# Moving every fifth tile of a four-expert final gating from VectorE to GpSimd

## Chip, cores and metric

One core of one Trainium2 chip runs the whole program. The metric is the device time of one execution in microseconds, as the median of several runs.

## The reference

The last stage of a graph network over 3125 nodes with 256 features mixes four experts. Each node takes its two best experts, and their results are added to `x`:

```python
topk_s, topk_i = jax.lax.top_k(scores, TOP_K)      # scores: (1, 3125, 4), TOP_K = 2
w = jax.nn.softmax(topk_s, axis=-1)
out = jnp.zeros_like(x)
for ei in range(NUM_EXPERTS):                      # 4
    g = jnp.where(topk_i == ei, w, 0.0).sum(-1)
    hh = jax.nn.gelu(x @ W1[ei] + b1[ei], approximate=False)
    out = out + g[..., None] * (hh @ W2[ei] + b2[ei])
# and the caller: x = x + out
```

`scores` comes from a graph attention over 32768 edges and self loops. Everything is float32.

## The kernel before

The nodes lie in 25 tiles (NT) of 128 rows, one node to a partition, and tiles are handled in five groups of five (OUT, U). The last stage first runs the four experts on TensorE, while GpSimd issues the 281 gathers of the attention; the experts' results stay in SBUF (three in `y`, the fourth over `S.xnT`). Then VectorE computes the attention with segmented scans, writes a table, GpSimd gathers one row for each node back from it (25 gathers), and VectorE works out the gates `S.gate1`. The last step is the gating: for each group of five tiles and each expert VectorE does one `scalar_tensor_tensor` for each tile, x = y * gate + x, on 128x256 float32, with a drain after each expert. It counts `tiled` up after each group, and SyncE then stores that group to the output, so that only the last group's store lies behind the arithmetic. TensorE, ScalarE and GpSimd have no work in this stretch.

Of the kernel before, what the change touches and what calls it, by code (L numbers as in the profile page):

```python
# [11 lines left out]
ALU = mybir.AluOpType  # L12
# [5 lines left out]
NT = -(-N // P)  # L18
NP = NT * P
D = 256  # L20
KD = D // P
U = 5
SLOTS = 4
OUT = NT // U
# [17 lines left out]
NE0, NE1 = 8, 4  # L42
# [688 lines left out]
def wait_for_event(pool, event, up_done, down_done):  # L731

    group, k = divmod(event - AHEAD, 2 * KH + U)
    if group < 0:
        return
    if k < 2 * KH:
        pool.wait_ge(up_done, group * 2 * KH + k + 1)
    else:
        pool.wait_ge(down_done, U + group * U + k - 2 * KH + 1)
# [489 lines left out]
def emit_gate_and_experts(nc, S, A, out):  # L1229
# [3 lines left out]
    sem = S.sem  # L1233
    gathered = [sem(f"gt_g{i}") for i in range(GRING)]
    drawn = [sem(f"gt_d{i}") for i in range(GRING)]
    unpacked, loaded, packed, turned, scanned, returned = (sem("gt_" + n) for n in ("unp", "in", "pack", "turn", "scan", "ret"))
    logit, expd, saved, kept = (sem("gt_" + n) for n in ("logit", "exp", "saved", "kept"))
    var_in, rooted, dz, de = (sem("gt_" + n) for n in ("var", "root", "dz", "de"))
    arrived1, arrived2, small, live1, live2 = (sem("f1_" + n) for n in ("w1", "w2", "small", "live1", "live2"))
# [5 lines left out]
    with ExitStack() as ctx:  # L1245
# [3 lines left out]
        y = sb("y", [P, (NE1 - 1) * NT * D], F32)  # L1249
# [21 lines left out]
        last_y = lambda t: S.xnT[:, :, t * P:(t + 1) * P]  # L1271
        halves = lambda a: a.rearrange("p (k n) -> p k n", k=KD)
# [16 lines left out]
        @block.sync  # L1289
        def _(sp):  # L1290
            def load(e):
                sp.dma_start(next1, W1[bass.ds(e, 1), :, :].rearrange("a (k p) h -> p (a k) h", p=P)).then_inc(arrived1, 16)

            def load2(e):
                sp.dma_start(next2, W2[bass.ds(e, 1), :, :].rearrange("a (k p) d -> p (a k) d", p=P)).then_inc(arrived2, 16)

            load(0)
            load2(0)
            with nc.allow_non_contiguous_dma(reason="biases, one element to a partition"):
                sp.dma_start(bias1[:], b1.rearrange("e (k p) -> p e k", p=P)).then_inc(small, 16)  # L1300
            sp.dma_start(b2_rows[:], b2.unsqueeze(0).to_broadcast([P, NE1, D])).then_inc(small, 16)
            with sp.Fori(1, NE1) as e:
                sp.wait_ge(live1, e)
                load(e)
                sp.wait_ge(live2, e)
                load2(e)
            for dst, name in ((b_gat, "b_gat"), (gamma, "ln_gamma"), (beta, "ln_beta")):
                sp.dma_start(dst[:], A[name].unsqueeze(0).to_broadcast([P, HW])).then_inc(loaded, 16)
            sp.wait_ge(kept, 1)
            sp.dma_start(S.gstate.rearrange("(p j) k -> p j k", p=P), land[:]).then_inc(saved, 16)  # L1310
            sp.wait_ge(saved, 16)
            x3 = S.x[:].rearrange("p (t d) -> p t d", d=D)
            rows = (NT - 1) * P
            for g in range(OUT):
                sp.wait_ge(tiled, g + 1)
                last = min((g + 1) * U, NT - 1)
                sp.dma_start(out[g * U * P:last * P, :].rearrange("(t p) d -> p t d", p=P), x3[:, g * U:last, :]).then_inc(done, 16)
            sp.dma_start(out[rows:N, :], x3[0:N - rows, NT - 1, :]).then_inc(done, 16)
            sp.wait_ge(done, 16 * (OUT + 1))

        @block.gpsimd
        def _(pool):
            pool.wait_ge(unpacked, 1)
            for j in range(J):
                turn, lane = divmod(j, GRING)
                if turn:
                    pool.wait_ge(gathered[lane], 16 * turn)
                wait_for_event(pool, j * NE1 * OUT * (PER + U) // J, up_done, down_done)
                pool.indirect_dma_start(land[:, j, :], None, S.table_gat,  # L1329
                                        bass.IndirectOffsetOnAxis(ap=source[:, j:j + 1], axis=0)).then_inc(gathered[lane], 16)  # L1330
            pool.wait_ge(saved, 16)
            for t in range(NT):
                turn, lane = divmod(t, GRING)
                if turn:
                    pool.wait_ge(drawn[lane], 16 * turn)
                pool.indirect_dma_start(sums[:, t, :], None, S.gstate,  # L1336
                                        bass.IndirectOffsetOnAxis(ap=S.gend[:, t:t + 1], axis=0)).then_inc(drawn[lane], 16)

        @block.vector
        def _(v):  # L1340
# [161 lines left out]
            v.drain()  # L1502
            nc.vector.tensor_tensor(S.gate1[:], first[:], second[:], ALU.add)
            v.drain()
            for g in range(OUT):
                for e in range(NE1):
                    for t in range(g * U, (g + 1) * U):
                        x_of = halves(S.x[:, t * D:(t + 1) * D])
                        y_of = last_y(t) if e == NE1 - 1 else halves(y[:, (e * NT + t) * D:(e * NT + t + 1) * D])
                        nc.vector.scalar_tensor_tensor(x_of, y_of, S.gate1[:, t, e:e + 1], x_of, ALU.mult, ALU.add)  # L1510
                    v.drain()  # L1511
                v.sem_inc(tiled, 1)
# [68 lines left out]
def build_kernel(nc, A, out):  # L1581
    with ExitStack() as ctx:
# [140 lines left out]
        with ExitStack() as stage:  # L1723
            S.xnT = sb("xnT1", [P, KD, NP], F32, stage)
            with ExitStack() as inner:
# [19 lines left out]
                with nc.Block() as block:  # L1745
# [11 lines left out]
                    def _(sp):  # L1757
                        sp.wait_ge(tabled, 1)
                        sp.dma_start(S.table_gat.rearrange("(t p) d -> p t d", p=P), S.gat_sb[:]).then_inc(stored, 16)
                        sp.wait_ge(stored, 16)  # L1760
            emit_gate_and_experts(nc, S, A, out)
        end_stage()

# [40 lines left out]
```

## Time and profile before

| | before |
|---|---|
| median of 3 runs (lowest to highest) | 3334.51 us (3331.74 to 3335.24) |
| time of the profiled execution | 3332.05 us |
| its span | 3330.3 us |
| gating on VectorE, in the timeline | 3280.06 to 3323.00 us |
| last store issued, end of the span | 3323.46 us, 3330.3 us |
| VectorE busy, 3281 to 3324 us | 40.42 of 43.00 us |
| GpSimd busy in the same stretch | 0.00 us |
| GpSimd `tensor_tensor`, 104x512 float32, at 126.69 us | 2.05 us |
| GpSimd `tensor_tensor`, 104x1024 float32, at 133.07 us | 2.70 us |
| GpSimd `tensor_scalar`, 104x1024 float32, at 136.00 us | 3.48 us |

The table's times inside the execution count from the start of the span. The last three rows are all that GpSimd does in this program in the kinds of operation that the change gives it; they come from an earlier stage, where VectorE was working too.

### The profile page before, as it was taken

The numbers are of one execution on the slowest core, as the hardware profiler recorded it, in microseconds if no ns is written. First come the engines' busy times: TensorE is split into PE (matmuls) and PEld (weight loads), VectorE is DVE, ScalarE is ACT, GpSimd is POOL, SyncE is SP. The second block draws the span as 40 slices with busy tenths as digits, with TensorE's granted clock in tenths as the row PEclk, the third lists the DMA queues.
The fourth block names the chain that finished last, engine by engine and source line by source line (L and its number), as shares of the span: only waits on it lengthen the run. The fifth ranks groups of instructions, "written<-read, shape, count | busy, mean of one in ns | idle before, by whom it ended". The sixth has DMA issues, their size and how long they took to land. (4 is left out here: it accounts for less than half of the span.)

```text
span 3330.3 us, 38404 instructions
## 1 busy us (share of the span) xinstructions
PE 2321.2 (70%) x10593; PEld 1799.9 (54%) x10594; DVE 1314.4 (39%) x2295; ACT 465.8 (14%) x1252; POOL 1872.2 (56%) x1858
## 2 busy tenths in 40 slices
PE   3319799766666556999999995666656636999700
PEld 3205499744444435777777775444444435777500
DVE  5784555643333343222222224333333252111366
ACT  0106400000000012222222221000000012222100
POOL 0200277577777742777777770777777504777511
PEclk9655555577777865999999997777777857999855
DMA  2102344233333321000000001333333201111011
GB/s 77 49 9 71 109 154 185 102 93 101 99 99 99 101 64 39 13 14 14 10 11 14 9 1 51 96 99 101 101 99 99 75 1 41 22 23 10 7 43 41
DMA packets 121592, 203.86 MB, mean 61 GB/s; under 512 B 55160, under 2 KB 81869, under 8 KB 119117
## 3 DMA queue, kind: packets, MB, share of 16 engines
q0 software_dynamic: 72256, 115.42, 14.0%
q1 hardware_dynamic: 49269, 87.74, 7.9%
q14 instruction: 49, 0.40, 0.0%
q8 instruction: 18, 0.29, 0.0%
HBM read 187.75 MB, written 15.28 MB: 61 GB/s over the span
## 5 line engine op out<-in xcount | busy, mean ns | idle before, releaser
L522 POOL DMA_INDIRECT a1rows<-table,k_esource x416 | 426.8, 1026 | 210.5 <-issue 113.6
L522 POOL DMA_INDIRECT a0rows<-table,k_src x416 | 431.2, 1037 | 149.1 <-issue 107.5
L594 PE MATMUL a1ps<-a1rows,a1w 128*128 x1024 | 344.4, 503 | 208.0 <-SPq L530 184.2
L594 PE MATMUL a0ps<-a0rows,a0w 128*128 x1024 | 340.4, 498 | 210.6 <-SPq L530 188.2
L992 POOL DMA_INDIRECT erecords<-k_rece x416 | 404.8, 973 | 141.4 <-issue 105.9
L594 PEld LDWEIGHTS a1ps<-a1rows,a1w 128*128 128x128 f32 x1024 | 250.6, 253 | 301.6 <-issue 254.9
L594 PEld LDWEIGHTS a0ps<-a0rows,a0w 128*128 128x128 f32 x1024 | 246.5, 249 | 304.1 <-issue 258.3
L992 POOL DMA_INDIRECT records<-k_recg x288 | 297.3, 1032 | 182.9 <-POOLq L898 84.5
L1329 POOL DMA_INDIRECT gt_land<-table_gat,gt_source x281 | 266.6, 949 | 232.3 <-DVEq L1358 143.5
L820 PE MATMUL f0up<-k_xnT,f0w 128*128 x1280 | 358.8, 439 | 15.5 <-DVE f0w L864 11.7
L830 PE MATMUL f0dn<-f0w,f0hid 128*128 128x256 f32 x1600 | 351.9, 379 | 0.0
L830 PEld LDWEIGHTS f0dn<-f0w,f0hid 128*128 128x128 f32 x1600 | 304.0, 190 | 41.3
L820 PEld LDWEIGHTS f0up<-k_xnT,f0w 128*128 128x128 f32 x1280 | 239.3, 191 | 128.3 <-ACT f0hid L852 15.4
L771 DVE SCALAR_TENSOR_TENSOR k_x<-f0dn,k_gate,k_x 128x256 f32 (+1 forms) x200 | 96.7, 484 | 425.0 <-PE f0dn L830 423.6
L852 ACT ACTIVATE f0hid<-f0up,f0b1now 128x384 f32<-128x384 f32 (+1 forms) x320 | 168.5, 527 | 451.0 <-PE f0up L820 450.7
L1556 PE MATMUL f1up<-k_xnT,gt_arena 128*128 x640 | 180.0, 440 | 16.1 <-DVE gt_arena L1373 15.3
L618 DVE TENSOR_TENSOR k_agg<-k_agg,a1ps 128x256 f32 x128 | 53.9, 421 | 338.2 <-PE a1ps L594 326.1
L618 DVE TENSOR_TENSOR a0acc<-a0acc,a0ps 128x257 f32 x128 | 54.1, 423 | 336.7 <-PE a0ps L594 324.6
L431 PEld LDWEIGHTS es_ps<-k_we_attn,es_ea 128*128 128x128 f32 x832 | 181.4, 333 | 3.3 <-issue 3.1
L431 PE MATMUL es_ps<-k_we_attn,es_ea 128*128 128x1 f32 x832 | 177.5, 349 | 0.0
L1566 PE MATMUL f1dn<-gt_arena 128*128 128x256 f32 x800 | 175.9, 379 | 0.0
L1566 PEld LDWEIGHTS f1dn<-gt_arena 128*128 128x128 f32 x800 | 152.0, 190 | 20.7
(438 smaller groups left out, 2569.5 us busy)
## 6 DMA issues: line engine op xcount, KB each, us to landing
es_ea<-in_eaT SPq DMA_DIRECT2D x16, 1664.0 KB, 6.6
es_lane<-lane_row SPq DMA_DIRECT2D x16, 832.0 KB, 8.0
so_rowl<-glane_row SPq DMA_DIRECT2D x32, 256.0 KB, 2.9
a0rows<-table,k_src POOLq DMA_INDIRECT x416, 2.8
erecords<-k_rece POOLq DMA_INDIRECT x416, 2.1
a1rows<-table,k_esource POOLq DMA_INDIRECT x416, 2.8
table<-k_tbl SPq DMA_DIRECT2D x10, 650.0 KB, 3.6
records<-k_recg POOLq DMA_INDIRECT x288, 2.1
```

Of the source, the lines that this page charges most:

```text
L431: nc.tensor.matmul(ps[i][:, 2, c:c + 1], ea[:, i, c * P:(c + 1) * P], S.we_attn[:, 0:1], start=True, stop=True).then_inc(step, 1)
L522: pool.indirect_dma_start(rows[:, (g + 1) % PLACES, i, :], None, table, bass.IndirectOffsetOnAxis(ap=source[:, c:c + 1], axis=0)).then_inc ...
L594: nc.tensor.matmul(ps[u][:, 0:width], w[:, u // 2, u % 2 * BG + i, :], rows[:, bass.ds(place, 1), i, 0:width].rearrange("p a w -> p (a w)" ...
L618: ins = nc.vector.tensor_tensor(part, part, ps[2 * b + k][:, 0:width], ALU.add)
L771: nc.vector.scalar_tensor_tensor(x_of(j), down[j][:, 0:D], gate_of(j), x_of(j), ALU.mult, ALU.add).then_inc(added, 1)
L820: ins = nc.tensor.matmul(up[q % 2][:, 0:size], w1[:, k, m * P:(m + 1) * P], S.xnT[:, k, bass.ds(g * (U * P) + a * P, size)], start=(k == 0 ...
L830: ins = nc.tensor.matmul(down[j][:, 0:D], hid[half][:, k, (j - a) * P:(j - a + 1) * P], w2[:, k, :], start=(k == 0), stop=(k == KH - 1))
L852: nc.scalar.activation(hid[half][:, m, :], up[q % 2][:, 0:(b - a) * P], ACT.Gelu, bias=bias_now[:, m:m + 1]).then_inc(hid_ready, 1)
L992: pool.indirect_dma_start(self.rec_dram, bass.IndirectOffsetOnAxis(ap=self.rec[:, c + 1, 0:1], axis=0), self.rec[:, c + 1, 1:R], None).the ...
L1329: pool.indirect_dma_start(land[:, j, :], None, S.table_gat, bass.IndirectOffsetOnAxis(ap=source[:, j:j + 1], axis=0)).then_inc(gathered[la ...
L1556: ins = nc.tensor.matmul(up[q % 2][:, 0:size], w1[:, k, m * P:(m + 1) * P], S.xnT[:, k, bass.ds(g * (U * P) + a * P, size)], start=(k == 0 ...
L1566: ins = nc.tensor.matmul(down[j][:, 0:D], hid[half][:, k, (j - a) * P:(j - a + 1) * P], w2[:, k, :], start=(k == 0), stop=(k == KH - 1))
```

## The change

For the last tile of each group (tiles 4, 9, 14, 19 and 24) GpSimd multiplies the four experts' results by their gates in place, and then adds them to `x` one after the other, with a drain behind each addition: 8 operations for a tile, 40 in all, each over 128x256 float32. VectorE keeps the other four tiles of each group, 80 operations in the place of 100, with the same drains. GpSimd waits for the gates (`gated`), and each store waits for `tiled` and for `pooled`.

```diff
+    gated, pooled = sem("gt_gated"), sem("gt_pooled")
...
                 sp.wait_ge(tiled, g + 1)
+                sp.wait_ge(pooled, g + 1)
...
+            pool.wait_ge(gated, 1)
+            for g in range(OUT):
+                t = g * U + U - 1
+                x_of = S.x[:, t * D:(t + 1) * D]
+                y_of = [y[:, (e * NT + t) * D:(e * NT + t + 1) * D] for e in range(NE1 - 1)] + [last_y(t)]
+                shape = lambda e: (lambda a: a) if e < NE1 - 1 else halves
+                for e in range(NE1):
+                    nc.gpsimd.tensor_scalar(y_of[e], y_of[e], S.gate1[:, t, e:e + 1], None, ALU.mult)
+                pool.drain()
+                for e in range(NE1):
+                    nc.gpsimd.tensor_tensor(shape(e)(x_of), shape(e)(x_of), y_of[e], ALU.add)
+                    pool.drain()
+                pool.sem_inc(pooled, 1)
...
             nc.vector.tensor_tensor(S.gate1[:], first[:], second[:], ALU.add)
             v.drain()
+            v.sem_inc(gated, 1)
             for g in range(OUT):
                 for e in range(NE1):
-                    for t in range(g * U, (g + 1) * U):
+                    for t in range(g * U, (g + 1) * U - 1):
```

## Rows read from the trace of the kernel before

**Rows 1.** Timeline, final gating: start us, us, engine, line, operation, operands, count.

```profile
3280.06 6.35 DVE L1510 SCALAR_TENSOR_TENSOR k_x<-gt_y,k_gate,k_x 128x256 f32<-128x256 f32 x15
```

**Rows 2.** Timeline, 118 to 136 us, VectorE and GpSimd both at work.

```profile
118.27 6.82 DVE L1093 TENSOR_TENSOR so_hott<-so_within,k_iota 128x6400 bf16<-128x6400 f32 x1
121.60 3.96 POOL L1066 CAST k_dstrow<-so_neari 104x512 f32<-104x512 int32 x1 [117.86 <-DMA so_neari<-in_dst_near]
...
133.07 2.70 POOL L1072 TENSOR_TENSOR k_away<-k_away 104x1024 f32<-104x1024 f32 x1
```

**Rows 3.** Timeline, 134 to 141 us: TensorE, each start released by a VectorE operation (L1103).

```profile
134.07 0.40 PE L1183 MATMUL so_psc<-so_hott,so_hotl 128*128 128x25 bf16 x8 [1.82 <-DVE so_hotl L1103]
...
136.90 0.40 PE L1183 MATMUL so_psc<-so_hott,so_hotl 128*128 128x25 bf16 x8 [2.44 <-DVE so_hotl L1103]
...
138.88 0.40 PE L1183 MATMUL so_psc<-so_hott,so_hotl 128*128 128x25 bf16 x8 [1.58 <-DVE so_hotl L1103]
...
140.01 0.39 PE L1183 MATMUL so_psc<-so_hott,so_hotl 128*128 128x25 bf16 x8 [0.74 <-DVE so_hotl L1103]
```

## The prediction
> In the last 50 us VectorE alone sets the end: it gates 100 tile results back to back in 42.9 us, 0.42 us each [rows 1], and only the last group's store follows. Taking 20 operations from it removes 20 x 0.42 + 0.2 = 8.6 us of that path, if the two engines can work side by side.
>
> The trace speaks against that. A GpSimd cast of 104x512, started during a two-input VectorE operation, lasted 3.96 us and ended 0.5 us after the VectorE operation did, as if it had been held until then [rows 2]. VectorE is held in turn: its L1103 operations (two SBUF inputs) released TensorE 1.13 us apart when GpSimd was idle, but 2.83 us apart while GpSimd's 1024-element tensor_tensor ran, and 1.98 us during its tensor_scalar [rows 2, 3]. So one GpSimd operation costs VectorE 1.7 us and 0.85 us there. The gating operations read two SBUF inputs as well. The Trainium skill ("SBUF — State Buffer", section "SBUF: two separate sides") says that such a VectorE operation and a GpSimd operation that reads SBUF exclude each other; this trace agrees with it.
>
> Scaled to 256 elements with a fixed part (by the same reading a 512-element tensor_tensor held VectorE for about 1.06 us, which makes 0.74 us at 256), I estimate 0.74 us for an addition and 0.4 us for a multiplication: 20 x 0.74 + 20 x 0.4 = 22.8 us. Net: 22.8 - 8.6 = +14.2 us. GpSimd's own chain, 40 operations that each also wait for one VectorE operation, is about 44 us, less than VectorE's 34.3 + 22.8 = 57 us, so VectorE still ends last.
>
> The strongest way to the other side: the engines overlap freely here and GpSimd keeps within 34 us, which gives 3326 us.
>
> I predict 3348 us, with 3333 to 3359 us as the range; faster by over 0.2% 0.11, within 0.2% 0.12, slower by over 0.2% 0.77.

## The result

The changed kernel takes 3342.21 us (median of 9 runs, 3337.08 to 3347.04) against 3331.74 us before, measured beside it (9 runs): the ratio is 1.0031, with a 95% interval of 1.0021 to 1.0041, or 7.0 to 13.7 us more. It is slower by over 0.2%, as forecast; the forecast was 3348 us.

The timeline of the kernel after, around the gating (start us, us, engine, line, operation, operands, count, and in brackets the idle time ahead):

```profile
3283.51 3.38 POOL L1347 TENSOR_SCALAR gt_y<-gt_y,k_gate 128x256 f32<-128x256 f32 x3 [17.86 <-DVEq L1519]
3283.51 5.96 DVE L1526 SCALAR_TENSOR_TENSOR k_x<-gt_y,k_gate,k_x 128x256 f32<-128x256 f32 x12
3286.87 1.03 POOL L1347 TENSOR_SCALAR k_xnT<-k_xnT,k_gate 128x256 f32<-128x256 f32 x1
3289.55 1.67 DVE L1526 SCALAR_TENSOR_TENSOR k_x<-k_xnT,k_gate,k_x 128x256 f32<-128x256 f32 x4
3291.33 5.17 DVE L1526 SCALAR_TENSOR_TENSOR k_x<-gt_y,k_gate,k_x 128x256 f32<-128x256 f32 x12
...
3297.05 2.72 POOL L1350 TENSOR_TENSOR k_x<-k_x,gt_y 128x256 f32<-128x256 f32 x3 [9.14 <-issue]
3299.30 7.24 DVE L1526 SCALAR_TENSOR_TENSOR k_x<-gt_y,k_gate,k_x 128x256 f32<-128x256 f32 x12
...
3326.54 2.11 DVE L1526 SCALAR_TENSOR_TENSOR k_x<-k_xnT,k_gate,k_x 128x256 f32<-128x256 f32 x4
...
3332.47 0.72 POOL L1350 TENSOR_TENSOR k_x<-k_x,k_xnT 128x256 f32<-128x256 f32 x1
3333.74 0.36 SPq L1320 DMA_DIRECT2D out_x<-k_x  x1
```

Twelve VectorE operations that answer to the row of before [rows 1] take 5.17 us while GpSimd is idle, the old pitch (fifteen took 6.35 us before), and 7.24 us beside it. VectorE's 80 operations last from 3283.51 to 3328.65 us, 45.1 us, where the 100 of before took 42.9 us. But VectorE no longer ends the gating: GpSimd does, at 3333.19 us, after 49.7 us. Between its first four multiplications and its first addition it is idle for 9.14 us, released by nothing that the profile shows.

The busy time by stretch shows it once more (stretch, its length, then busy time and count for PE, PEld, DVE, ACT, POOL; granted clock, DMA share, GB/s):

```profile
3283.50:3287.90 4.40, 0.00 (x0) 0.00 (x0) 4.24 (x9) 0.00 (x0) 4.39 (x4) 0.50 0.00 0
3287.90:3297.00 9.10, 0.00 (x0) 0.00 (x0) 8.69 (x22) 0.00 (x0) 0.00 (x1) 0.50 0.00 0
3297.00:3328.70 31.70, 0.00 (x0) 0.00 (x0) 30.64 (x52) 0.00 (x0) 28.68 (x31) 0.50 0.24 83
3328.70:3333.20 4.50, 0.00 (x0) 0.00 (x0) 0.00 (x0) 0.00 (x0) 3.92 (x6) 0.50 0.00 0
```

An operation that is cut by the edge of a stretch is counted in both. VectorE does 22 operations in the 9.1 us in which GpSimd stands still, about 0.41 us each, and then 52 in 31.7 us, about 0.61 us each. In the last row it is done and GpSimd works alone.

From the start of the gating to the end of the span it is 57.0 us after and 50.2 us before, 6.8 us more. The two profiled executions differ by 10.3 us; nearly all of the rest lies ahead of the gating, which began 3.45 us later in this execution. The medians differ by 10.5 us.

### The profile page after: what moved, and what is told of

Its sections match the earlier page's. It is cut to its first block and busy times, and to the rows that moved or that the text cites. A ratio compares the mean times of both kernels' runs of the same rounds, so it can differ in the third digit from the quotient of the medians.

```text
span 3340.5 us, 38453 instructions
## 1 busy us (share of the span) xinstructions
PE 2313.9 (69%) x10593; PEld 1793.8 (54%) x10594; DVE 1316.8 (39%) x2275; ACT 466.7 (14%) x1252; POOL 1915.8 (57%) x1898
```

## The experiments

Two theories. Exclusion: VectorE's operations with two SBUF inputs and GpSimd's operations hold each other up, and that is the loss. Slow GpSimd: its 40 operations, with a drain that costs 9 us, are too long by themselves. All edits are to the changed kernel; medians of 10 runs against a kernel before of 3331.6 to 3331.7 us, where nothing else is said.

### VectorE's part alone

```diff
-                sp.wait_ge(pooled, g + 1)
...
-            pool.wait_ge(gated, 1)
-            for g in range(OUT):
...
-                pool.sem_inc(pooled, 1)
```

> GpSimd's gating and the stores' wait for it are taken out of the changed kernel: tiles 4, 9, 14, 19 and 24 stay ungated, so a fifth of the gating arithmetic is left out. This is the removal from VectorE alone. All theories expect VectorE at its old pitch of 0.42 us, a gating of 34.3 us in place of 42.9 us before, and a time 8.6 us below the kernel before. If the time is only 4 to 6 us below, some of the changed kernel's loss lies ahead of the gating (its gating began 3.4 us later in the profiled execution than before).

Measured: 3325.66 us, ratio 0.9981 (0.9972 to 0.9991). Each group's row is back at 5.16 to 5.17 us for twelve, and the gating is 35.0 us, 7.9 us shorter than before. So this is what the change could have gained in the gating. The median fell by only 6.0 us (interval 3.0 to 9.3 us); the expectation had named 4 to 6 us as a sign of a loss ahead of the gating, and the interval leaves that open.

### GpSimd first, VectorE behind it

```diff
             v.sem_inc(gated, 1)
+            v.wait_ge(pooled, OUT)
```

> VectorE begins its 80 operations only when GpSimd has finished all five tiles, so the two never work side by side. Exclusion theory: GpSimd's multiplications, 1.13 us apart beside VectorE, shrink to about 0.5 us, and VectorE's 80 operations take 34.3 us again. Rival, GpSimd is just slow: the multiplications stay at 1.1 us and GpSimd's chain stays near 49.7 us. The idle stretch of 9.1 us between GpSimd's first multiplications and its first addition: if VectorE starves GpSimd, it disappears; if it is a cost of the first drain or addition, it stays. Exclusion theory with that cost kept: GpSimd's chain about 20 x 0.5 + 20 x 0.85 + 9 = 36 us, and the time about +27 us over the kernel before.

One run: 3368.24 us, 36.6 us over the kernel before, where the exclusion theory had 27 us. Its timeline, GpSimd's first tile and its last operation, with VectorE waiting:

```profile
3278.82 2.73 POOL L1347 TENSOR_SCALAR gt_y<-gt_y,k_gate 128x256 f32<-128x256 f32 x3 [17.78 <-DVEq L1519]
3281.53 0.91 POOL L1347 TENSOR_SCALAR k_xnT<-k_xnT,k_gate 128x256 f32<-128x256 f32 x1
3291.59 2.45 POOL L1350 TENSOR_TENSOR k_x<-k_x,gt_y 128x256 f32<-128x256 f32 x3 [9.15 <-issue]
3294.18 0.72 POOL L1350 TENSOR_TENSOR k_x<-k_x,k_xnT 128x256 f32<-128x256 f32 x1
3295.11 2.72 POOL L1347 TENSOR_SCALAR gt_y<-gt_y,k_gate 128x256 f32<-128x256 f32 x3 [0.20 <-issue]
...
3323.31 0.72 POOL L1350 TENSOR_TENSOR k_x<-k_x,k_xnT 128x256 f32<-128x256 f32 x1
```

The five tiles take 45.2 us (3278.82 to 3324.03 us) with VectorE idle. A multiplication is 0.91 us, not the 0.5 us that the exclusion theory expected, and an addition 0.72 us, as beside VectorE. The idle 9.15 us are there too, so VectorE does not starve GpSimd in them. Slow GpSimd explains 45.2 of the 49.7 us of GpSimd's chain; exclusion is left with 4.5 us.

### One of VectorE's inputs from PSUM

The gated data is another's, so the sum is not the reference's; counts and sizes are the same.

```diff
-nc.vector.scalar_tensor_tensor(x_of, y_of, S.gate1[:, t, e:e + 1], x_of, ALU.mult, ALU.add)
+nc.vector.scalar_tensor_tensor(x_of, halves(down[t % U][:, 0:D]), S.gate1[:, t, e:e + 1], x_of, ALU.mult, ALU.add)
```

> VectorE's operations read the expert's result from a PSUM tile of the same size instead of SBUF (the sum is then of other data), so they have one SBUF input; GpSimd is unchanged. Exclusion theory: with one SBUF input there is nothing to exclude, VectorE's 80 operations are back at 0.41 to 0.45 us each and end after about 35 us (45.1 us in the changed kernel), and GpSimd's multiplications fall from 1.13 to about 0.5 us each, so its chain falls from 49.7 us to about 36 us and the time by 12 to 14 us, to 2 to 4 us below the kernel before. Rival, GpSimd is just slow: VectorE speeds up or not, but GpSimd's chain, which ended last, stays near 49.7 us and the time does not move from the changed kernel's.

Measured: 3335.06 us, ratio 1.0013 (1.0004 to 1.0023). The timeline:

```profile
3276.85 34.76 DVE L1526 SCALAR_TENSOR_TENSOR k_x<-f1dn,k_gate,k_x 128x256 f32<-128x256 f32 x80
3276.85 2.73 POOL L1347 TENSOR_SCALAR gt_y<-gt_y,k_gate 128x256 f32<-128x256 f32 x3 [17.71 <-DVEq L1519]
...
3289.62 2.46 POOL L1350 TENSOR_TENSOR k_x<-k_x,gt_y 128x256 f32<-128x256 f32 x3 [9.14 <-issue]
...
3321.38 0.72 POOL L1350 TENSOR_TENSOR k_x<-k_x,k_xnT 128x256 f32<-128x256 f32 x1
```

Both engines work side by side and neither is held: VectorE's 80 operations take 34.8 us, as alone, and GpSimd's three multiplications 2.73 us, as alone. So the mutual slowing is real and comes with VectorE's second SBUF input. But GpSimd still takes 45.3 us and ends last, so the expected fall by 12 to 14 us was a miss: the median fell by about 7 us, GpSimd's part of the gating by 4.4 us, and the kernel did not get below the one before.

### The drain's cost moved into idle time

```diff
+        warm = sb("warm", [P, 3, 16], F32)
...
+            nc.gpsimd.memset(warm[:, 0, :], 0.0)
+            pool.drain()
+            nc.gpsimd.memset(warm[:, 1, :], 0.0)
+            nc.gpsimd.tensor_tensor(warm[:, 2, :], warm[:, 0, :], warm[:, 0, :], ALU.add)
+            pool.drain()
             pool.wait_ge(gated, 1)
```

> While GpSimd waits for the gates it runs a small memset, a drain, a second memset and a tensor_tensor on a 16-column scratch tile, and a drain. If the 9.1 us of idle GpSimd ahead of its first addition is a cost of the first drain or addition after the gathers, it moves into the idle time before the gates; GpSimd's chain falls from 49.7 to about 41 us, more of it now beside VectorE, which then ends last at about 46 to 48 us: the time falls by 2 to 4 us below the changed kernel's, and is still above the kernel before. If VectorE starves GpSimd in that stretch, the idle time stays and so does the time.

Measured: 3335.88 us, ratio 1.0015 (1.0005 to 1.0024). The timeline, GpSimd ahead of the gates, then a part of the gating:

```profile
3260.65 0.14 POOL L1341 MEMSET gt_warm<- 128x16 f32 x1
3269.90 0.11 POOL L1343 MEMSET gt_warm<- 128x16 f32 x1 [9.12 <-issue]
3269.97 0.64 POOL L1344 TENSOR_TENSOR gt_warm<-gt_warm 128x16 f32<-128x16 f32 x1
...
3278.37 7.37 DVE L1532 SCALAR_TENSOR_TENSOR k_x<-gt_y,k_gate,k_x 128x256 f32<-128x256 f32 x12
...
3318.05 0.72 POOL L1356 TENSOR_TENSOR k_x<-k_x,k_xnT 128x256 f32<-128x256 f32 x1
3323.41 1.67 DVE L1532 SCALAR_TENSOR_TENSOR k_x<-k_xnT,k_gate,k_x 128x256 f32<-128x256 f32 x4
```

The 9.12 us now stand between the two memsets, where only the drain is; the tensor_tensor behind follows at once. GpSimd's gating is 40.4 us, and VectorE, which now meets GpSimd at all five tiles, ends last after 46.7 us, as expected. The gating fell by 3.0 us, within the expected 2 to 4 us; the median fell by some 6 us and is still over the kernel before.

### Both together

The two edits above in one kernel (the sum is again not the reference's).

> Both single changes together: VectorE reads one operand from PSUM (so no exclusion between the engines), and the drain that costs 9.1 us behind the gathers is run while GpSimd waits for the gates. If the loss is made of these two alone, GpSimd's chain is its undisturbed work, 45.3 - 9.0 = 36.3 us, VectorE's is 34.8 us, the gating takes 36.3 us against 42.9 us before, and the time is 6.6 us below the kernel before (ratio about 0.998). Rival, each of them alone hides a further cost of GpSimd (its store waits, or the late start of the stage): the time is no lower than the kernel before.

Measured: 3327.65 us, ratio 0.9988 (0.9978 to 0.9998). The timeline:

```profile
3276.55 34.76 DVE L1532 SCALAR_TENSOR_TENSOR k_x<-f1dn,k_gate,k_x 128x256 f32<-128x256 f32 x80
3276.56 2.73 POOL L1353 TENSOR_SCALAR gt_y<-gt_y,k_gate 128x256 f32<-128x256 f32 x3 [8.27 <-DVEq L1525]
...
3312.10 0.72 POOL L1356 TENSOR_TENSOR k_x<-k_x,k_xnT 128x256 f32<-128x256 f32 x1
```

GpSimd takes 36.3 us and VectorE 34.8 us, both as summed beforehand; the median is 4.1 us below the kernel before, and its interval (0.7 to 7.3 us) holds the expected 6.6 us. Of the kernels here in which GpSimd takes its fifth, only the one without both costs is faster than the kernel before.

### A drain behind the first gathers

```diff
                 pool.indirect_dma_start(land[:, j, :], None, S.table_gat,
...
+            pool.drain()
             pool.wait_ge(saved, 16)
```

> One drain more in GpSimd's program, behind its 281 gathers and ahead of its wait for the 25 later ones, in idle time. If the drain's cost grows with the number of gathers issued since the last drain, the drain ahead of the first addition falls from 9.1 us to about 25/306 of it, 0.7 us. If every first drain behind gathers costs the same, it stays at 9.1 us. If only the first drain of the stage costs, it falls to 0.1 us. In the first and the last case the gating takes about 46.7 us, as with the drain run ahead.

The new drain follows the 281st gather, and 25 gathers follow it. One run: 3336.65 us. The first addition's row in its timeline:

```profile
3287.13 0.91 POOL L1351 TENSOR_TENSOR k_x<-k_x,gt_y 128x256 f32<-128x256 f32 x1 [2.20 <-issue]
```

The idle time ahead of it is 2.20 us: neither 9.1 nor 0.1 us, and three times the 0.7 us of plain proportion. The trace also holds the drains themselves. The new one lies in time that is idle anyway, behind the last of the 281 gathers, which started at 3137.2 us and took 0.94 us (line, count, length in ns as least, median and most, then the start in us):

```profile
L1333 POOLq DRAIN  x1: 14721/14721/14721, 3130.5 to 3130.5; - x1
```

The record begins while the gathers are still under way and ends at 3145.2 us, 7.0 us behind the last of them. So the cost was split, not lowered: 7.0 us behind the 281 gathers and 2.1 to 2.2 us behind the other 25 make the 9.1 us of one drain behind all 306. The 25, which read another table, cost more each. The gating took 47.1 us.

## Why the prediction was right in direction and half wrong in its reasons

**The main cause.** GpSimd's share of the gating is longer by itself than the whole gating was. With VectorE standing idle, GpSimd's 40 operations took 45.2 us, against the 42.9 us in which VectorE had gated all 25 tiles; 36.3 us of that are the operations with their short drains and 9.0 us are one drain behind the gathers. Working beside VectorE adds 4.5 us, which gives the 49.7 us of the changed kernel. The stores wait for both engines, so the end moves by 49.7 - 42.9 = 6.8 us: 2.3 us that are there with VectorE idle, and 4.5 us from working side by side.

**What was right.** That VectorE alone set the end before, and that 8.6 us would be saved if GpSimd cost nothing: with GpSimd's gating left out the gating fell by 7.9 us, and the kernel by 0.19%, or 6.0 us. That the two engines hold each other up was also right: twelve VectorE operations took 7.24 us beside GpSimd and 5.17 us without, and with one input read from PSUM the effect was gone (80 operations in 34.8 us beside a working GpSimd). The Trainium skill ("SBUF — State Buffer", section "SBUF: two separate sides") names the same condition, two SBUF inputs on VectorE against a GpSimd operation that reads SBUF.

**The term that was mis-sized: what a GpSimd operation costs VectorE.** I took 0.74 us for an addition and 0.4 us for a multiplication, 22.8 us in all, scaled down from operations of 512 and 1024 elements. VectorE's 80 operations last 35.0 us alone. It lost 45.1 - 35.0 = 10.1 us in the changed kernel, and 46.7 - 35.0 = 11.7 us when the first drain had been run ahead of the gates and it met GpSimd at every tile: 0.3 us for each of 40. The trace of the changed kernel shows the split. First GpSimd's four multiplications, then its four additions:

```profile
3309.05 3.74 POOL L1347 TENSOR_SCALAR gt_y<-gt_y,k_gate 128x256 f32<-128x256 f32 x3 [0.20 <-issue]
3312.77 1.03 POOL L1347 TENSOR_SCALAR k_xnT<-k_xnT,k_gate 128x256 f32<-128x256 f32 x1
3313.95 2.55 POOL L1350 TENSOR_TENSOR k_x<-k_x,gt_y 128x256 f32<-128x256 f32 x3
3316.64 0.72 POOL L1350 TENSOR_TENSOR k_x<-k_x,k_xnT 128x256 f32<-128x256 f32 x1
```

And VectorE in the same stretches, eight operations in 4.00 us and then five in 3.84 us (the eighth of the first row is the first of the second, still beside a multiplication):

```profile
3309.64 4.00 DVE L1526 SCALAR_TENSOR_TENSOR k_x<-gt_y,k_gate,k_x 128x256 f32<-128x256 f32 x8
...
3312.94 3.84 DVE L1526 SCALAR_TENSOR_TENSOR k_x<-gt_y,k_gate,k_x 128x256 f32<-128x256 f32 x5
```

Beside the multiplications VectorE keeps 0.50 us an operation, not far from its 0.42 us. In the second row it is 0.77 us an operation, and operations begun beside an addition start 0.87 us apart, one for each addition with its drain, while the additions keep their 0.72 us. Set against VectorE's pitch alone (35.0 us for 80), over all tiles of both kernels, four multiplications cost VectorE 0.4 to 0.8 us and four additions 1.6 to 1.7 us: by this estimate some 0.15 us and 0.4 us each, against the 0.4 us and 0.74 us that I took. A lock held for the whole of each operation, which is how the Trainium skill has it in the same section, does not fit the multiplications: four of them alone take 3.64 us and eight VectorE operations alone 3.4 us, 7.0 us one after another, and here they shared 4.75 us.

**The step that failed: GpSimd's own chain, and who ends last.** I put it at 44 us, below VectorE's 57 us, with VectorE ending last. Measured were 49.7 and 45.1 us, with GpSimd last. The 44 us was 1.1 us for each of 40 operations, waits for VectorE included; they came to 40.7 us with their short drains, so that part was even a little high. But 36.3 us of them stay when nothing holds GpSimd up (a multiplication takes 0.91 us alone, an addition with its drain 0.87 us), so waits for VectorE were a small part of it. And no term stood for the first drain behind the gathers: 9.1 us, the same with VectorE at work, idle, or reading PSUM, and found between two memsets when those were put around a drain ahead of the gates. That cost stood in the trace of the kernel before. There GpSimd's closing drain of the stage comes behind the same 306 gathers; the last gather, and the drain (its length in ns as least, median and most, then its start in us; the record begins while gathers are still under way):

```profile
3261.38 0.95 POOL L1336 DMA_INDIRECT gt_arena<-gstate,k_gend  x1 [0.31 <-issue]
L1245 POOLq DRAIN  x1: 24004/24004/24004, 3247.4 to 3247.4; - x1
```

The drain ends at 3271.4 us, 9.0 us behind the last gather, in time in which GpSimd had nothing to do. The change put a drain in front of work that the end waits for.

**The rival case of 3326 us**, free overlap with GpSimd done within 34 us, needed more than free overlap. With the mutual slowing removed but the drain in place, GpSimd took 45.3 us and the kernel was 0.13% slower than before; with the drain's cost hidden but the slowing in place, VectorE took 46.7 us and the kernel was 0.15% slower; with both gone the gating took 36.3 us and the kernel was 0.12% faster (interval 0.02% to 0.22%), at 3327.65 us. So either cost alone is enough to undo the gain, and 3326 us was near only in the last case; even there GpSimd needed more than the 34 us of the rival.

**Why the number still came near.** By luck in part. The predicted +14.2 us charged VectorE 22.8 us for contention where it lost 10.1 us, and put VectorE at the end of the path; by that path the end would have moved by 45.1 - 42.9 = 2.2 us. What moved it by 6.8 us was GpSimd's chain, 9.0 us of it a drain that the prediction did not have. The forecast of 3348 us also started from an earlier median of the kernel before, 3334.5 us; measured beside the changed kernel it was 3331.7 us. From the start of the gating to the end of the span the traces show +6.8 us; the medians show +10.5 us, interval 7.0 to 13.7 us. What is above 6.8 us is not in the gating. The last gather of the aggregation ahead of this stage already started 5.8 us later in the profiled execution after (2643.7 against 2637.9 us), in code that is the same; over eight profiled executions of the kernels here the gating started anywhere from 3276.55 to 3283.51 us. In all five changed kernels that were timed in several runs the median lies 0.6 to 3.7 us above what the trace shows from the gating on, most of all in the changed kernel itself, though in the other four the interval holds the trace's figure. Whether any of that belongs to the change stays open.

## What to carry to other kernels

Price a helper engine's share by its own whole chain first, every operation and every drain: here a fifth of the work took GpSimd 36.3 us where VectorE needed 7.9 us for it, so with these 40 operations and drains the split could gain no more than 6.6 us. Price what it costs the other engine in the same unit: a tile handed over saves VectorE about 1.6 us (7.9 us for five) and, with both operands in SBUF, costs it about 2.3 us (11.7 us for five). By that estimate no smaller share would have gained either; none was tried, and neither was a shorter form of GpSimd's arithmetic. Look for the drains in the trace of the kernel before: a cost that lies in idle time there is paid once work stands behind it. Where GpSimd has just issued many gathers, run its first drain in time that is idle anyway. And here an operand of VectorE's in PSUM freed both engines.

## What the runs showed of the hardware that was not expected

- The first drain on GpSimd behind the stage's 306 gathers took 9.1 us (five traces, 9.12 to 9.15 us of idle time). In three of them the 9.1 us began over 20 us after the last gather had been issued, so 20 us of waiting did not lower it. Split in two it was 7.0 us behind 281 gathers and 2.1 us behind 25. In the kernel before, the drains that close earlier stages end 5.8 us behind the last of 176 gathers, 8.6 us behind the last of 416 (twice) and 8.1 us behind the last of 528, so the number of gathers alone does not set it. Drains with no gather ahead of them cost 0.12 to 0.21 us. What else sets the cost was not tried.
- On 128x256 float32, GpSimd's tensor_scalar with one gate per partition, a one-input operation, took 0.91 us, longer than its two-input tensor_tensor with 0.72 us. The Trainium skill ("GPSIMD Engine Reference", section "When to use GPSIMD") calls one-input operations roughly line-rate and two-input ones about 2x slower than VectorE. Here, against VectorE's 0.42 us for multiply and add together, the addition alone is 1.7x and the multiplication 2.2x; the measurement decides here.
